# Three-pass keys and values, and direct queries for the first two groups, in an attention and mixture-of-experts layer

## What was changed

The key and value weights join the stream of chunks that are cut, and lose their own buffers. The latents of the keys and of the values are each split into a high and a low part, by one copy on ScalarE and one subtraction on VectorE. Keys and values are then three-pass products. Queries of groups 0 and 1 are no longer cut: a plain fp32 product with the raw weights as the stationary operand, a head's 128 columns at a time, gives them already turned, from an unsplit copy of the core's own tokens (`xT_own`). The copy to `q_sb` and the turns through `psX` go for these two groups. There are seven raw slots in place of six, keys' weights are loaded ahead of the first queries', and the fixed orders of ScalarE and VectorE are rearranged.

```diff
--- before.py
+++ after.py
@@ -39,7 +39,7 @@
 PAIRS = N_SHARED_PAIRS + NE // 2
 QUARTER = 512
-RAW_SLOTS, CUT_SLOTS = 6, 5
+RAW_SLOTS, CUT_SLOTS = 7, 5
@@ -48,7 +48,7 @@
 def weight_stream():
-    stream = [("lat", 0), ("q", 0), ("k", 0), ("q", 1), ("v", 0)]
+    stream = [("lat", 0), ("k", 0), ("q", 0), ("q", 1), ("v", 0)]
     for i in range(NG):
         stream += [("o", j) for j in PROJECTED[i][0] + PROJECTED[i][1]]
         if i + 2 < NG:
@@ -72,7 +72,7 @@
-BY_QUARTERS = 2
+BY_QUARTERS = 1
 def piece_quarters(c):
@@ -80,9 +80,9 @@
-WHOLE = ("k", "v")
-CUT = [c for c, (what, _) in enumerate(STREAM) if what not in WHOLE]
-RING_AT = {c: n for n, c in enumerate(CUT)}
+DIRECT = 2
+CUT = [c for c, (what, i) in enumerate(STREAM) if what != "q" or i >= DIRECT]
+CUT_AT = {c: n for n, c in enumerate(CUT)}
 PIECES = [(c, q) for c in CUT for q in range(0, quarters(c), piece_quarters(c))]
 PIECE_AT = {(c, q + j): n for n, (c, q) in enumerate(PIECES) for j in range(piece_quarters(c))}
...
@@ -151,6 +152,7 @@
         mask = sb("mask", [P, P + S])
         x_own = sb("x_own", [P, HID])
         xT_hi, xT_lo = cut_pair("xT", [P, CH, S])
+        xT_own = sb("xT_own", [P, CH, OWN])
         bn = sb("bn", [P, 5, 12])
         mean_var = sb("mean_var", [P, 5, 2])
         veps = sb("veps", [P, 5])
@@ -169,8 +171,9 @@
         sb, cut_pair = allocators(ExitStack())
-        lat = sb("lat", [P, 2, 2 * UPC, S])[:, :, 0:UPC, :]
+        lat_hi, lat_lo = zip(*[cut_pair(f"lat{part}", [P, UPC, S]) for part in ("k", "v")])
         x_other, xn_other, xn_own = (sb(n, [P, HID]) for n in ("x_other", "xn_other", "xn_own"))
+        lat = sb("lat", [P, 2, UPC, S])
         free()
         sb, cut_pair = allocators(ExitStack())
@@ -180,7 +183,6 @@
         probs = sb("probs", [P, 2, P + S])
         k_t = sb("k_t", [P, NG, S])
         v_hi, v_lo = cut_pair("v", [P, KT, NG * D])
-        w_whole = {what: sb(f"w_{what}_raw", [P, 4 * QUARTER]) for what in WHOLE}
         free()
         sb, cut_pair = allocators(ExitStack())
...
@@ -228,25 +231,24 @@
         def landed(c, q):
-            n = RING_AT[c]
             if c == AT["lat", 0] and q < 2:
                 return lat_half_landed, 16
-            return raw_landed[n % RAW_SLOTS], 16 * (n // RAW_SLOTS + 1)
+            return raw_landed[c % RAW_SLOTS], 16 * (c // RAW_SLOTS + 1)
         def used_up(c):
             what, i = STREAM[c]
-            return {"q": (q_mm, i + 1), "lat": (lat_mm, 4), "o": (w_mm, i + 1),
+            return {"q": (q_mm, i + 1), "lat": (lat_mm, 4), "k": (k_mm, NG), "v": (v_mm, 4), "o": (w_mm, i + 1),
                     "gu": (gu_mm, i + 1), "dn": (d_mm, i + 1)}[what]
         def is_cut(c, q):
             return cut_done, PIECE_AT[c, q] + 1
         def raw_piece(c, q):
-            return raw[RING_AT[c] % RAW_SLOTS][:, q * QUARTER:(q + piece_quarters(c)) * QUARTER]
+            return raw[c % RAW_SLOTS][:, q * QUARTER:(q + piece_quarters(c)) * QUARTER]
         def cut_piece(slots, c, q):
-            return slots[RING_AT[c] % CUT_SLOTS][:, q * QUARTER:(q + piece_quarters(c)) * QUARTER]
+            return slots[CUT_AT[c] % CUT_SLOTS][:, q * QUARTER:(q + piece_quarters(c)) * QUARTER]
         def lat_view(bank, e):
@@ -264,12 +266,11 @@
             def chunk(c):
                 what, i = STREAM[c]
-                if what in WHOLE:
-                    sp.dma_start(w_whole[what][:], dram[what][i]).then_inc(whole_landed[what], 16)
-                    return
-                slot, before = RING_AT[c] % RAW_SLOTS, RING_AT[c] - RAW_SLOTS
-                if before >= 0:
-                    sp.wait_ge(cut_done, sum(k <= CUT[before] for k, _ in PIECES))
+                slot, before = c % RAW_SLOTS, c - RAW_SLOTS
+                if before in CUT_AT:
+                    sp.wait_ge(cut_done, sum(k <= before for k, _ in PIECES))
+                elif before >= 0:
+                    sp.wait_ge(*used_up(before))
                 if what == "lat":
                     for half, signal in enumerate((lat_half_landed, raw_landed[slot])):
                         at = slice(2 * half * QUARTER, 2 * (half + 1) * QUARTER)
...
@@ -352,10 +348,22 @@
                     if c == CH - 1 or t == 1 and c == 1:
                         mm.then_inc(turn_mm, 1)
+            def direct_queries(g):
+                c = AT["q", g]
+                pe.wait_ge(xT_own_done, 1)
+                pe.wait_ge(*landed(c, 0))
+                for h in range(HPG):
+                    for ch in range(CH):
+                        at = ch * QUARTER + h * D
+                        mm = nc.tensor.matmul(bank_direct[g][:, h * OWN:(h + 1) * OWN], raw[c % RAW_SLOTS][:, at:at + D],
+                                              xT_own[:, ch, :], start=ch == 0, stop=ch == CH - 1)
+                mm.then_inc(q_mm, 1)
             def queries(g, chs=range(CH)):
-                if g:
-                    pe.wait_ge(q_sb_done, g)
+                if g > DIRECT:
+                    pe.wait_ge(q_sb_done, g - DIRECT)
                 if g in (2, 3):
                     pe.wait_ge(k_done, 2 * g + 2)
@@ -369,10 +377,9 @@
                         mm.then_inc(q_mm, 1)
             def turn_queries(g):
-                pe.wait_ge(q_sb_done, g + 1)
-                if g:
-                    pe.wait_ge(q_done, g)
+                pe.wait_ge(q_sb_done, g - DIRECT + 1)
+                pe.wait_ge(q_done, g)
                 for h in range(HPG):
                     mm = nc.tensor.transpose(psX[:, h * P:(h + 1) * P], q_sb[:, h * D:(h + 1) * D], ident[:])
                 mm.then_inc(qT_mm, 1)
@@ -387,40 +394,44 @@
                     if c == CH - 1:
                         mm.then_inc(lat_mm, 1)
-            def latents_ready():
-                pe.wait_ge(lat_even_done, 8)
-                pe.wait_ge(lat_odd_done, 8)
             def keys(g, bank):
-                for c in range(UPC):
-                    at = c * NG * D + g * D
-                    mm = nc.tensor.matmul(bank, whole("k", slice(at, at + D)), lat[:, 0, c, :],
-                                          start=c == 0, stop=c == UPC - 1)
+                terms = [weights(AT["k", 0], slice(c * NG * D + g * D, c * NG * D + (g + 1) * D)) for c in range(UPC)]
+                for c, (hi, lo) in enumerate(terms):
+                    nc.tensor.matmul(bank, hi, lat_hi[0][:, c, :], start=c == 0, stop=False)
+                    nc.tensor.matmul(bank, lo, lat_hi[0][:, c, :], start=False, stop=False)
+                pe.wait_ge(lat_lo_done, 1)
+                for c, (hi, _) in enumerate(terms):
+                    mm = nc.tensor.matmul(bank, hi, lat_lo[0][:, c, :], start=False, stop=c == UPC - 1)
                 mm.then_inc(k_mm, 1)
             def early_keys(g):
-                latents_ready()
+                pe.wait_ge(lat_hi_done, 1)
                 if g >= 2:
                     pe.wait_ge(k_done, g - 1)
                 keys(g, bank_k[g % 2][:, 0:S])
             def late_keys(g):
-                pe.wait_ge(q_sb_done, g // 2)
+                if g == 4:
+                    pe.wait_ge(q_done, 2)
+                else:
+                    pe.wait_ge(q_sb_done, 1)
                 for j in range(2):
                     keys(g + j, psQ[:, j * S:(j + 1) * S])
             def values(n):
                 t, half = n % 2, n // 2
+                pe.wait_ge(lat_hi_done, 2)
+                pe.wait_ge(lat_lo_done, 2)
                 if n >= 2:
                     pe.wait_ge(v_lo_done, n)
                 for c in range(UPC):
                     at = c * NG * D + half * QUARTER
-                    mm = nc.tensor.matmul(bank_v[n], lat[:, 1, c, t * P:(t + 1) * P],
-                                          whole("v", slice(at, at + QUARTER)), start=c == 0, stop=c == UPC - 1)
+                    mm = three(bank_v[n], lat_hi[1][:, c, t * P:(t + 1) * P], lat_lo[1][:, c, t * P:(t + 1) * P],
+                               *weights(AT["v", 0], slice(at, at + QUARTER)), c == 0, c == UPC - 1)
                 mm.then_inc(v_mm, 1)
             def scores(g):
@@ -488,17 +499,15 @@
             turn_x(1)
             keep_warm(WARM_FIRST)
             latents()
-            queries(0)
+            direct_queries(0)
             early_keys(0)
-            turn_queries(0)
             early_keys(1)
             scores(0)
             early_keys(2)
             early_keys(3)
-            queries(1)
+            direct_queries(1)
             values(0)
             values(1)
-            turn_queries(1)
             for i in range(NG):
                 before, behind = PROJECTED[i]
@@ -633,12 +642,15 @@
                 low(xT_hi_done, 2 + half, xT_lo[:, cs, P:], bank_x[1][half].rearrange("p (c q) -> p c q", c=2),
                     xT_hi[:, cs, P:], xT_lo_done)
-            def odd_latents(j):
+            def latents_out(j, e):
                 dve.wait_ge(lat_mm, j + 1)
-                src, head = lat_view(bank_lat[j], 1), 2 * j + 1
```

(91 more changed lines are left out.)

## The computation

```python
# x: (4, 256, 512) float32; H, HK, D = 32, 8, 128; 8 groups of 4 query heads
q  = (h @ Wq.T)                    # h = layernorm(x); 512 -> 8 groups of 4 heads x 128
kc, vc = h @ Wk_down.T, h @ Wv_down.T   # per key head 32 latents each
lat = concatenate([kc, vc], -1)    # over heads: 512 latents
k_cmp, v_cmp = split(lat, 2)       # the first four heads' latents, the last four heads'
k, v = k_cmp @ Wk_up.T, v_cmp @ Wv_up.T   # 256 -> 8 heads x 128
attn = softmax(where(causal, q @ k.T / sqrt(D), -1e9))
x = x + layernorm((attn @ v) @ Wo.T)
x = x + layernorm(moe(layernorm(x)))      # shared 512, 16 experts x 128, top 2
```

## The kernel as it stood

| | |
|---|---|
| time, median of 3 runs | 162.32 us (162.2 to 162.35) |
| the profiled execution | 162.27 us, span of its slowest core 159.5 us |
| spans of the eight cores | 158.2 to 159.5 us, granted clock 0.994 to 1.0 |
| TensorE matmul busy (PE) | 151.1 us, 95% of the span |
| VectorE busy (DVE) | 135.3 us, 85% |
| ScalarE busy (ACT) | 114.1 us, 72% |
| PE's share of the chain that ended last | 81% |
| DVE's share of that chain | 7% |

### One profiled run, no edit

One profiled execution on the slowest core, in us unless ns is written; L12 is line 12 of the kernel. 1 busy time (PEld: TensorE's weight loads), 2 busy tenths in 40 slices (PEclk: granted clock), 3 DMA queues, 4 the chain that ended last, 5 costly groups with the idle time before them and its releaser, 6 DMA issues.

```text
span 159.5 us, 2482 instructions; the slowest of 8 cores (158.2 to 159.5 us)
## 1 busy us (share of the span) xinstructions
PE 151.1 (95%) x826; PEld 125.9 (79%) x826; DVE 135.3 (85%) x321; ACT 114.1 (72%) x212; POOL 3.6 (2%) x12
## 2 busy tenths in 40 slices
PE   6998999999999999999999999999999999999980
PEld 6798778498776688888788888887777888888870
DVE  1855919499699799989999898999899999999864
ACT  3254664989697989888897986973755887778600
POOL 1300000000000000000000000011000000000001
PEclk9999999999999999999999999999999999999999
DMA  4999999999997845675777456092657489996001
GB/s 140 214 261 311 332 341 327 343 335 331 331 327 279 275 144 193 259 230 230 265 263 263 134 175 224 0 324 75 185 210 242 156 311 310 289 313 225 0 0 66
DMA packets 6635, 36.81 MB, mean 231 GB/s; under 512 B 864, under 2 KB 1248, under 8 KB 3040
## 3 DMA queue, kind: packets, MB, share of 16 engines
q1 hardware_dynamic: 6480, 36.54, 69.5%
q10 hardware_dynamic: 144, 0.13, 0.2%
HBM read 36.41 MB, written 0.26 MB: 230 GB/s over the span
## 4 chain that ended last, share of the span: by engine, by line
PE 81%; DVE 7%; DMA 6%; ACT 3%; issue 1%; SPq 1%; DVEq 0%; ACTq 0%
PE psQ L321 6%; PE psQ L322 6%; PE psQ L325 6%; PE psS L321 6%; PE psS L325 6%; PE psS L322 6%; DMA raw<-w_lat 6%; PE psS L435 4%; PE psW L321 4%; PE psW L322 3%; PE psW L325 3%; DVE cut_lo L600 3%; PE psW L422 3%; PE psS L434 3%; PE psT L397 2%; PE psX L377 2%
## 5 line engine op out<-in xcount | busy, mean ns | idle before, releaser
L600 DVE TENSOR_TENSOR cut_lo<-raw,cut_hi 128x1024 fp32r<-128x1024 f32 (+1 forms) x68 | 76.5, 1156 | 9.2 <-ACT cut_hi L844 9.0
L844 ACT ACTIVATE cut_hi<-raw 128x1024 fp32r<-128x1024 f32 (+1 forms) x68 | 65.2, 1006 | 4.0 <-DMA raw<-w_q 2.0
L901 ACT ACTIVATE probs<-probs,nmax 128x128 f32<-128x128 f32 (+1 forms) x32 | 14.2, 445 | 4.8 <-DVE nmax L663 4.7
L321 PE MATMUL psS<-cut_hi,xT_hi 128*128 128x512 f32 x40 | 16.1, 403 | 0.1
L322 PE MATMUL psS<-cut_lo,xT_hi 128*128 128x512 f32 x40 | 15.8, 395 | 0.0
L325 PE MATMUL psS<-cut_hi,xT_lo 128*128 128x512 f32 x40 | 15.5, 396 | 0.0
L321 PE MATMUL psW<-cut_hi,o_hi 128*128 128x512 f32 x32 | 13.1, 411 | 0.4 <-issue 0.4
L321 PE MATMUL psQ<-cut_hi,xT_hi 128*128 128x512 f32 x32 | 12.9, 403 | 0.0
L322 PE MATMUL psQ<-cut_lo,xT_hi 128*128 128x512 f32 x32 | 12.6, 394 | 0.0
L325 PE MATMUL psQ<-cut_hi,xT_lo 128*128 128x512 f32 x32 | 12.6, 394 | 0.0
L322 PE MATMUL psW<-cut_lo,o_hi 128*128 128x512 f32 x32 | 12.6, 394 | 0.0
(11 more groups left out here) (159 smaller groups left out, 308.5 us busy)
## 6 DMA issues: line engine op xcount, KB each, us to landing
raw<-w_gu SPq DMA_DIRECT2D x10, 1024.0 KB, 6.2
raw<-w_q SPq DMA_DIRECT2D x8, 1024.0 KB, 17.6
raw<-w_o SPq DMA_DIRECT2D x8, 1024.0 KB, 6.8
raw<-w_dn SPq DMA_DIRECT2D x10, 512.0 KB, 6.6
raw<-w_lat SPq DMA_DIRECT2D x2, 512.0 KB, 7.6
w_k_raw<-w_k SPq DMA_DIRECT2D x1, 1024.0 KB, 14.5
w_v_raw<-w_v SPq DMA_DIRECT2D x1, 1024.0 KB, 18.5
x_own<-x SPq DMA_DIRECT2D x1, 256.0 KB, 3.1
```

What stands on the lines that cost most here:

```text
L321: nc.tensor.matmul(dst, hi_l, hi_r, start=start and n == 0, stop=False)
L600: nc.vector.tensor_tensor(cut_piece(cut_lo, c, q), raw_piece(c, q), fp(cut_piece(cut_hi, c, q)), ALU.subtract).then_inc(cut_done, 1)
L844: return nc.scalar.activation(dst, src, ACT.Copy)
L901: nc.scalar.activation(p, p, ACT.Exp, bias=nmax[:, i:i + 1], accum_out=rsum[:, i:i + 1]).then_inc(exp_done, 1)
```

## A guess before measuring

TensorE, busy 95% of the span, was taken as the bound: keys save 1.2 us, values 1.3 us, direct queries cost 0.5 us, net 2.0 us; 0.2 us lost at VectorE leaves 1.8 us, so 160.5 us, range 159.7 to 161.9 us.

## On the chip

Faster: a run takes 1.1% less time than it did.

The changed kernel takes 160.33 us (median of 22 runs), and the kernel before 162.24 us (median of 23 runs beside them). The ratio is 0.989, with a 95% interval of 0.9872 to 0.9907, or 1.8 us less. The forecast was 160.5 us.

A forecast was written before the change was run, and what follows sets the result against it.

The forecast's parts named there:

- TensorE bounds the part that is changed: Keys, values and queries of groups 0 and 1: TensorE, busy 95% of the span, has them one after another on the chain.
- A key group falls from 0.87 to 0.72 us, a block of values from 1.72 to 1.4 us, 2.5 us in all: TensorE's key and value products in six passes: 1.2 us less over eight key groups, 1.3 us less over four value blocks.
- The direct queries add 0.5 us for the two groups: Queries of groups 0 and 1 on TensorE: 3.5 us a group as plain products, against 3.25 us with passes and turn.
- The new order of the loads: Loading keys' weights ahead of the first queries' weights: the prediction gave no time for it.
- VectorE keeps back 0.2 us of the shift: At the low part of the first turned probabilities, reached by VectorE at 34.63 us without a pause: 0.2 us of gain lost.
- The sum, 1.8 us: Whole kernel: 2.0 us net less on TensorE, minus 0.2 us lost at VectorE, gives 1.8 us.
- The way to the slower side: Late latent splits and value-weight splits: TensorE waits over 2 us before first attention, 162.9 us; slower by over 0.2%: 0.08.

## Looking back

### Why the forecast of 160.5 us held, and which of its steps did not

The measured 1.8 us (ratio 0.989) has two causes of about the same size, and only one was foreseen. That their sum met the forecast of 1.8 us is luck.

**About 0.9 us comes out of TensorE's shorter key and value products, net of what the direct queries cost.** The median span of the slowest core is 158.2 us for the changed kernel with idle products at its end, and 159.15 us for the kernel before, measured on the same chip. (In the runs behind the 160.33 us the changed kernel's span was 158.5 us. The kernel before took 162.24 us beside them, 0.35 us more than the 161.89 us on that chip.) With the keys and values alone put back to plain products, the changed kernel's whole gain went (161.84 us, ratio 1.0007 to the kernel before), and the span was 160.05 us. With only their products changed to six fast passes in the kernel before, and no splits, the span fell by 1.5 us. Starts of TensorE's work on core 0 show where it goes (us; "plain" is the changed kernel with keys and values put back, "products" the kernel before with only their products changed):

| | before | products | plain | after |
|---|---|---|---|---|
| first product of the latents | 11.45 | 10.87 | 10.66 | 11.54 |
| first queries | 17.17 | 16.61 | 16.65 | 17.71 |
| first turn of probabilities | 31.97 | 30.51 | 32.13 | 31.98 |
| scores of group 2 | 44.45 | 42.55 | 44.61 | 43.84 |
| scores of group 3 | 54.66 | 52.45 | 54.81 | 53.71 |
| from the first row to the last | 43.21 | 41.58 | 44.15 | 42.17 |

The changed kernel is 1.04 us shorter over this stretch. The products give 2.56 us (8 x 0.16 and 4 x 0.32). Against them stand 0.64 us for the direct queries, 0.32 us of longer waiting for ScalarE, and 0.45 us more ahead of the first queries, of which 0.17 us is the wait for their weights. That leaves 1.15 us. With the products alone 1.63 us arrive. There too 0.32 us go into the longer wait for ScalarE. Another 0.3 us go at the first scores: they begin 0.06 to 0.07 us after ScalarE's copy of the turned queries ends, in the kernel before as with the products alone, so shorter keys ahead of them gain nothing. The last 0.3 us are open.

**About 0.9 us comes from outside the span, and has nothing to do with what is computed.** In the median the kernel before took 2.7 to 2.8 us more than its slowest core's span (2.15 to 3.10 us over single executions). Each of seven other kernels (the changed one and six variants) took 1.8 us more (1.74 to 1.92). Twelve idle products behind TensorE's last one, beside closing steps that nobody waits for, took the kernel before from 161.89 to 160.88 us at the same span. They did nothing for the changed kernel. The length of TensorE's program is what sets them apart: 826 matmul instructions for the one kernel with 2.8 us, 850, 858, 882 or 906 for those with 1.8 us. An idle engine at the end is not the cause, since five of those kernels leave TensorE as idle there as before.

The DMA packets show what differs there. Queue q8 carries instructions, in packets of 16 KiB. In the profiled execution of every longer program all eight cores moved the seventh such packet before their last instruction. It began between 140.0 and 153.9 us. In that of the kernel before only core 7 did so (152.54 us). On cores 0, 1, 2, 4 and 5 it came 1.75 to 1.89 us after the last instruction and took 0.88 to 1.41 us. The traces of cores 3 and 6 hold no seventh packet. The page of the slowest core counts packets inside the span only, before and then after:

```profile
q8 instruction: 6, 0.10, 0.2%
```

```profile
q8 instruction: 7, 0.11, 0.3%
```

So the late packet starts about when the other kernels are done, 1.8 us behind their span, and takes about as long as the kernel before takes more. The Trainium skill, "Runtime: NRT & Kernel Launch", section "Instruction fetch mechanics", says that an engine's program is streamed in blocks of 16 KiB, 256 instructions, and that a jump to a target outside the window held makes the engine wait for a fetch. The packets here have that size, 16,384 bytes. A closing jump that meets such a fetch for one length of program and not for another would fit these numbers. The fetch and the effect of the length are shown. That a jump asks for it, and that the end of the execution waits for it, is inferred from the times.

The steps of the prediction, point by point:

- *TensorE bounds the part that is changed.* Right. Between 60 and 100 us it is busy for all 40 us on either side, and the stages there begin earlier by what TensorE saved ahead of them.
- *A key group falls from 0.87 to 0.72 us, a block of values from 1.72 to 1.4 us, 2.5 us in all.* Right: 0.71 us and 1.40 us measured. By the Trainium skill, "TensorE: Matmul & The Clock Gate", section "Back-to-back issue gap", a warm isolated product has a gap of its columns over 2.4 GHz plus 2.5 ns. An estimate from that is 0.109 us for 256 columns and 0.216 us for 512. The trace shows a step of 0.12 us and of 0.23 us at a granted clock of 1.0, so the measured steps are somewhat longer and were the ones to use.
- *The direct queries add 0.5 us for the two groups.* Slightly mis-sized. A group takes 3.57 us, against 3.25 us for the old product and its turns, 0.64 us for two. The rest of the change costs more than these products: with plain keys and values its span was 1.0 us over that of the kernel before, with 0.3 us of it lost before the first queries.
- *The new order of the loads had no term in the sum.* Missed. With the keys' weights loaded ahead, those of the first queries land at about 17.7 us, and TensorE waited for them 0.2 to 0.6 us on seven of eight cores of the changed kernel, and 1.1 us on one core with six raw slots. With only half of them to load, the wait was gone on seven of eight cores.
- *VectorE keeps back 0.2 us of the shift.* This step failed, whatever the size of its term. VectorE gains nothing (34.87 us against 34.63 us for the first low part), but TensorE had no wait for it. ScalarE took the place: it copies the turned queries of group 2 out after two cuts that take 2.0 us together, and TensorE waits 0.56 us for them in place of 0.24 us. Shorter products alone, without any other part of the change, brought the same 0.56 us.
- *The sum, 1.8 us.* The number came out by luck, not by this sum. Inside the span it was 0.9 to 1.1 us. The other 0.9 us was in no row of instructions, since a span does not hold it.
- *The way to the slower side: splits end late and hold up the first attention step by over 2 us.* It did not happen. The splits did end near 21 us, as the sum had it: the low part of the key latents was made from 20.42 us on, and the first keys began at 21.38 us, when the direct queries were done.

### What to carry to other kernels

Compare the change in measured time with the change in span before giving a gain to the code. Where they differ, look at the DMA packets behind the last instruction, and try a kernel that differs only in its length, such as a few idle products behind the last one. Splitting small plain fp32 products into three fast passes pays where the engine that multiplies sets the time and the splits end while it does something else. It is priced in the net: what was moved to make room for it (here direct queries and a reordered stream) cost 1.0 us of span, about half of the 2.1 us that the products gave (a median span of 160.05 us with plain products, 157.95 us with three-pass products and six slots).

### What was not expected of the hardware

The time outside the span isn't a constant of the chip. Its median was 2.7 to 2.8 us for one program and 1.80 to 1.82 us for seven others. One step of 1.0 us, or 0.6% of the time, came from 12 products that compute nothing. With them a 16 KiB instruction packet began to move by 153.9 us on all eight cores. Without them it began on five cores only about 1.8 us after the last instruction.
